# A two-half causal softmax attention on eight cores: the order of its matmuls, maxima, exponentials and weighted sums

**Trace summary.** The page is one execution under the profiler, slowest core; times in us unless marked ns, Lnnn a source line. Parts: engine busy times, 40 slices in busy tenths (PEclk is TensorE's granted clock), DMA queues, the critical chain, the costliest instruction groups (busy, mean ns, idle before and its releaser), DMA issues.

```text
span 362.8 us, 6327 instructions; the slowest of 8 cores (360.4 to 362.8 us)
## 1 busy us (share of the span) xinstructions
PE 344.8 (95%) x2086; PEld 257.0 (71%) x2086; DVE 260.8 (72%) x659; ACT 208.2 (57%) x446; POOL 182.4 (50%) x211
## 2 busy tenths in 40 slices
PE   7999999999999999999999999999899899988986
PEld 7876878777777878778777767766765565644655
DVE  3796886787696777776786798877765586772763
ACT  1697776466655565676466667374234547473553
POOL 3378476547666448466638677564210425232520
PEclk9999999999999999999999999999999899999998
DMA  7981102005402001000000000007300000000002
GB/s 161 294 252 42 59 0 52 24 0 150 147 0 74 0 0 60 1 1 2 2 0 0 3 0 2 2 1 218 102 0 0 1 2 0 3 1 0 2 2 58
DMA packets 9381, 15.57 MB, mean 43 GB/s; under 512 B 2563, under 2 KB 6276, under 8 KB 9222
## 3 DMA queue, kind: packets, MB, share of 16 engines
q1 hardware_dynamic: 8806, 14.92, 14.4%
q10 hardware_dynamic: 544, 0.26, 0.2%
HBM read 14.65 MB, written 0.52 MB: 42 GB/s over the span
## 4 chain that ended last, share of the span: by engine, by line
PE 77%; DVE 11%; ACT 4%; issue 4%; POOL 1%; DMA 1%; SPq 0%; DVEq 0%; POOLq 0%; ACTq 0%
PE proj L1004 16%; PE ps_w L1115 12%; PE ps_o L1076 7%; PE ps_s L1055 7%; PE ps_o L1070 7%; PE ps_u L1089 5%; PE ps_y_c L2098 2%; PE ps_f_c L2030 2%; PE ps_b_c L2074 2%; PE ps_f_c L2010 2%; DVE qT L592 1%; DMA x_sb<-in_x 1%; DVE max_scrap_c L1787 1%; PE ps_f_c L2041 1%; DVE qT L614 1%
## 5 line engine op out<-in xcount | busy, mean ns | idle before, releaser
L920 POOL TENSOR_TENSOR swapped<-swapped,sin_sb 128x512 f32<-128x512 f32 x40 | 53.2, 1335 | 36.5 <-ACT swapped L796 36.5
L944 POOL TENSOR_TENSOR v_dec_lo<-v_dec,v_dec_hi 128x512 fp32r<-128x512 f32 x28 | 36.3, 1296 | 37.4 <-ACT v_dec_hi L831 37.0
L1004 PE MATMUL proj<-xnT_hi,wkq_hi 128*128 128x512 f32 x74 | 43.2, 584 | 0.1
L934 POOL TENSOR_TENSOR q_dec<-qT,outer_sb 128x512 f32<-128x512 f32 x28 | 41.0, 1463 | 4.1 <-DVE qT L592 2.5
L795 ACT ACTIVATE swapped<-proj 64x512 f32<-64x512 f32 x37 | 22.0, 596 | 25.3 <-PE proj L1004 25.2
L820 ACT ACTIVATE v_dec<-v_rows,vdecay_sb 128x128 f32<-128x128 f32 x112 | 35.6, 389 | 0.3
L840 ACT ACTIVATE oT_hi<-ps_o 128x512 fp32r<-128x512 f32 x28 | 16.7, 595 | 32.6 <-PE ps_o L1076 32.6
L592 DVE TENSOR_TENSOR qT<-qT,swapped 128x512 f32<-128x512 f32 x32 | 32.9, 1048 | 1.5 <-POOL swapped L920 1.4
L1055 PE MATMUL ps_s<-qT,kT 128*128 128x512 f32 x64 | 33.3, 602 | 0.7 <-DVE qT L592 0.6
L634 DVE TENSOR_TENSOR oT_lo<-ps_o,oT_hi 128x512 fp32r<-128x512 f32 x28 | 19.3, 690 | 18.9 <-ACT oT_hi L840 18.9
L1076 PE MATMUL ps_o<-scores,v_rows 128*128 128x512 f32 x64 | 32.8, 594 | 0.0
(11 more groups left out here) (330 smaller groups left out, 864.5 us busy)
## 6 DMA issues: line engine op xcount, KB each, us to landing
raw_wo<-in_wo SPq DMA_DIRECT2D x4, 512.0 KB, 4.0
w<-in_w SPq DMA_DIRECT2D x2, 1024.0 KB
raw_kq<-in_wkq SPq DMA_DIRECT2D x3, 640.0 KB, 4.3
x_sb<-in_x SPq DMA_DIRECT2D x4, 256.0 KB, 6.5
rope_c<-in_a_rope SPq DMA_DIRECT2D x1, 1024.0 KB, 8.2
decay_sb<-in_decay SPq DMA_DIRECT2D x1, 768.0 KB, 11.2
outer_sb<-in_outer SPq DMA_DIRECT2D x1, 768.0 KB, 14.2
sel_in_c<-in_a_sel SPq DMA_DIRECT2D x1, 768.0 KB, 7.8
```

What stands on the lines that cost most here:

```text
L920: nc.gpsimd.tensor_tensor(swapped[:, r % NSWAP, :], swapped[:, r % NSWAP, :], sin[:, f * HALF:(f + 1) * HALF], ALU.mult)\
L934: nc.gpsimd.tensor_tensor(q_dec[:, s % 2, :, :], qT[:, f, :, i * P:(i + 1) * P], outer[:, g * GROUP:(g + 1) * GROUP, :], ALU.mult).then_in ...
L944: nc.gpsimd.tensor_tensor(v_dec_lo[:, n % 2, :], v_dec[:, n % 2, :], v_dec_hi[:, n % 2, :].bitcast(F32), ALU.subtract)\
L1004: last = nc.tensor.matmul(dst, lhs(k, a), rhs(k, b), start=i == 0, stop=i == len(PRODUCTS) - 1)
```

**Old kernel.**

| | us |
|---|---|
| median of 3 runs | 364.91 (364.24 to 365.44) |
| the profiled execution, time | 364.54 |
| its span, slowest core | 362.8 |
| TensorE busy | 344.8 (95%) |
| VectorE busy | 260.8 (72%) |
| ScalarE busy | 208.2 (57%) |
| GpSimd busy | 182.4 (50%) |

**Task.**

```python
# x: (4, 1024, 256) after a layer norm; 16 query heads, 4 key and value heads, of 16 channels
q = _rope((x @ Wq + bq) by heads)
k = _rope((x @ Wk + bk) by heads)
v = (x @ Wv + bv) by heads
scores = einsum(q, k) / sqrt(d)
att = softmax(where(tril, scores, -inf))
y = einsum(att, v)      # the einsum sums over the 4 query heads of a group
x = x + y @ Wo + bo
```

**Patch.** The step-by-step schedule is replaced by one written order of tokens. A token is a kind, a first index and a second; M tokens stand for two maxima pieces (one of each head), E for two exponential pieces, A for one group of four weighted sums, S for taking a unit's sums, H for the high part of the second half's rotation, B for the bias, R for the router's roots, C for its counts. Maxima pieces alternate between the two heads. The waits of TensorE on kinds K, Q, Z, M, U and O are stated for the new order.

```diff
-MAX_PIECES = [[(h, i, s0, min(s0 + SPAN, (i + 1) * P)) for h in (HP * p, HP * p + 1) for i in range(f * ST, (f + 1) * ST)
-               for s0 in range(0, (i + 1) * P, SPAN)] for f, p in UNITS]
+MAX_PIECES = [[(h, i, s0, min(s0 + SPAN, (i + 1) * P)) for i in range(f * ST, (f + 1) * ST) for s0 in range(0, (i + 1) * P, SPAN)
+               for h in (HP * p, HP * p + 1)] for f, p in UNITS]
...
-def schedule():
...
-    steps[-1] += [("X", 0, k) for k in range(DK)] + [("P", 0, ab) for ab in range(2)] + [("X", 1, k) for k in range(DK)]
-    steps[-1] += [("V", 0, 0)] + [("K", 0, h) for h in range(2)] + [("Q", 0, 0)] + [("K", 0, h) for h in range(2, 4)] + maxima[0]
-    steps[-1] += [("Q", 0, 1), ("P", 1, 0), ("Z", 0, 0), ("P", 1, 1)]
-    spread(maxima[1], 0, 4)
-    spread([("K", 1, 0), ("K", 1, 1), ("Q", 1, 0)], 3, 5)
-    steps[5] += [("Z", 0, 1)]
-    spread(maxima[2], 5, 14)
-    steps[8] += [("V", 1, 0)]
-    spread([("K", 1, 2), ("K", 1, 3), ("Q", 1, 1)], 11, 14)
-    steps[14] += [("Z", 1, 0)]
-    spread(maxima[3], 15, 29)
-    steps[30] += [("Z", 1, 1)]
...
+ORDER = [(token[0], int(token[1]), int(token[2:])) for token in """
+    X00 X01 P00 P01 X10 X11 V00 P10 K00 Q00 P11 K01 K03 Q01 H10 M00 M01 M02 V10 M03
+    K02 K11 M10 Q10 M11 Z00 M12 K10 M13 E00 K13 M20 E01 Z01 E02 M21 M22 M23 A00 E03
+    M24 E04 M25 Q11 E05 M26 K12 M27 A01 S00 M30 E06 Z10 E07 B00 A02 M31 M32 E08 A03
+    M33 E09 M34 M35 S01 E010 Y00 E011 M36 E012 Y01 E013 M37 A04 U00 E014 Z11 E015 A05 E016
+    O00 O01 E017 A06 A07 S02 E018 E019 Y10 R00 E020 A08 E021 W00 W01 E022 A09 E023 C00 A010
+    A011 S03 Y11 U10 O10 O11 W10 W11
+    """.split()]
...
                 if kind == "K":
-                    if b == 0:
-                        pe.wait_ge(w.ready, w.READY)
-                        pe.wait_ge(lo_ready[a], 1)
...
+                if kind in "KQZ":
+                    pe.wait_ge(lo_ready[a], 1)
...
-            for m in range(-1, NE + 1):
-                if m == NE:
-                    value_quad(NQUADS - 1)
-                    add_x(0)
-                for slot in SCHEDULE[m]:
+            for kind, a, b in ORDER:
+                slot = (kind, a, b)
+                if kind == "M":
+                    for k in range(HP):
+                        fill((kind, a, HP * b + k))
+                elif slot in SLOT_NO:
                     fill(slot)
...
+                if kind == "E":
+                    for m in range(HP * b, HP * b + HP):
+                        exp_piece(m)
+                if kind == "A":
+                    value_quad(b)
+                    if b == NQUADS - 1:
+                        add_x(0)
...
-                if 0 <= m < NE:
-                    exp_piece(m)
-                if m >= LAG and m % QUAD == LAG % QUAD:
-                    value_quad(m // QUAD - 1)
```

More of the change, by code:

```diff
@@ L1510 @@
 NQUADS = NE // QUAD
-RING, LAG = 3 * QUAD, 6
+RING = 3 * QUAD
 SCORE_BANKS = 3
@@ L1557 @@
-SCHEDULE = schedule()
-RING_SLOTS = [s for m in range(-1, NE + 1) for s in SCHEDULE[m]]
+ORDER = [(token[0], int(token[1]), int(token[2:])) for token in """
[6 more added lines that the diff above has]
+    """.split()]
@@ L1559, with slots_of_token, taken_with @@
+def slots_of_token(kind, a, b):
+    return [(kind, a, HP * b + i) for i in range(HP)] if kind == "M" else [(kind, a, b)]
+RING_SLOTS = [slot for token in ORDER if token[0] in "XPVKQMZYUOW" for slot in slots_of_token(*token)]
 SLOT_NO = {s: n for n, s in enumerate(RING_SLOTS)}
 BY_ACT, NBANKS = "XKQZUW", 4
-SUMS_AT = [min(last + LAG - 1, NE) for last in LAST_OF]
 def taken_before(slot, by_act):
     return sum((s[0] in BY_ACT) == by_act for s in RING_SLOTS[:SLOT_NO[slot]])
+def taken_with(slots, by_act):
+    return max(taken_before(slot, by_act) for slot in slots) + 1
@@ L1780, in maximum @@
                 dve.wait_ge(ring_filled, SLOT_NO[slot] + 1)
+                if (u, n) == (0, 0):
+                    dve.wait_ge(w.ready, w.READY)
                 dst, src = w.part_max[:, h, i, s0 // SPAN:s0 // SPAN + 1], ps_f[SLOT_NO[slot] % NBANKS][:, 0:s1 - s0]
@@ L1835, in _ @@
             layernorm(1, range(ST // 2))
-            for m in range(-1, NE + 1):
[L1837 to L1858, removed]
+            for kind, a, b in ORDER:
+                if kind == "P":
+                    if (a, b) == (0, 1):
+                        layernorm(1, range(ST // 2, ST))
+                    rotate(a, b)
+                if kind == "V":
+                    dve.wait_ge(w.ready, w.READY)
+                    values(a)
+                if kind == "M":
+                    for k in range(HP):
+                        maximum(a, HP * b + k)
+                if kind == "Y":
+                    normalise(a, b)
+                if kind == "O" and a == 0:
+                    add_output(b)
+                    dve.wait_ge(ring_dve, taken_before((kind, a, b), False) + 1)
+                    router.statistics(dve, b, dot_scraps)
+                if kind == "O" and a == 1:
+                    slot = (kind, a, b)
+                    dve.wait_ge(ring_filled, SLOT_NO[slot] + 1)
+                    router.statistics(dve, 2 + b, dot_scraps, [ps_f[SLOT_NO[slot] % NBANKS][:, n * D:(n + 1) * D] for n in range(2)])
+                if kind == "C":
                     count(0)
@@ L1888, in _ @@
             pool.wait_ge(w.weights_in, w.WEIGHTS * 16)
[L1889 to L1893, removed]
+            for kind, a, b in ORDER:
+                if (kind, a, b) == ("P", 1, 1):
+                    rotate_second_half()
+                if kind == "E":
+                    for m in range(HP * b, HP * b + HP):
+                        if DIAGONAL[m]:
+                            mask(m)
+                if kind == "B":
+                    add_bias(0)
+                    add_bias(1)
+                if kind == "R":
                     for i in range(2):
@@ L1896, in _ @@
                         router.weigh(pool, i)
-                if DIAGONAL[m]:
-                    mask(m)
             for i in range(2, 4):
@@ L1952, in _ @@
             act.wait_ge(w.weights_in, w.WEIGHTS * 16)
[L1953 to L1956, removed]
-                for slot in SCHEDULE[m]:
[L1958 to L1967, removed]
-                    high(1)
-                if 0 <= m < NE:
-                    exponential(m)
+            for kind, a, b in ORDER:
+                slot = (kind, a, b)
+                if slot == ("K", 0, 0):
+                    high(0)
+                if slot == ("W", 1, 0):
+                    take_x(0)
+                if kind in BY_ACT:
+                    take(slot)
+                if slot == ("W", 1, 0):
+                    router.compare_ahead(act, 2, weights_row, ahead[2])
+                    router.less_ahead(act, 2, ahead[2])
+                if kind == "H":
+                    high(1)
+                if kind == "S":
+                    take_sums(b)
+                if kind == "E":
+                    for m in range(HP * b, HP * b + HP):
+                        exponential(m)
             take_x(1)
@@ L2028, in fill @@
                     if n == 0:
-                        pe.wait_ge(ring_act, taken_before(("Q", f, p), True) + 1)
+                        pe.wait_ge(ring_act, taken_with([("Q", f, p)] + [("K", f, h) for h in range(HP * p, HP * p + HP)], True))
                     last = nc.tensor.matmul(dst[:, 0:s1 - s0], qT_front[:, p, i * P:(i + 1) * P], kT[:, h, s0:s1], start=True, stop=True)
@@ L2043, in fill @@
                 if kind == "U":
-                    pe.wait_ge(ring_dve, taken_before(("Y", a, HP - 1), False) + 1)
+                    pe.wait_ge(ring_dve, taken_with([("Y", a, p) for p in range(HP)], False))
                     for i in range(2):
@@ L2048, in fill @@
                 if kind == "O":
-                    if b == 0:
-                        pe.wait_ge(ring_act, taken_before(("U", a, 0), True) + 1)
+                    pe.wait_ge(ring_act, taken_before(("U", a, 0), True) + 1)
                     up = b * CKV
@@ L2107, in _ @@
             pe.wait_ge(w.ready, w.READY)
-            for m in range(-1, NE + 1):
-                if m == NE:
-                    value_quad(NQUADS - 1)
-                    add_x(0)
-                for slot in SCHEDULE[m]:
-                    fill(slot)
[L2114 to L2119, removed]
-                    exp_piece(m)
-                if m >= LAG and m % QUAD == LAG % QUAD:
-                    value_quad(m // QUAD - 1)
+            for kind, a, b in ORDER:
+                slot = (kind, a, b)
+                if kind == "M":
+                    for k in range(HP):
+                        fill((kind, a, HP * b + k))
+                elif slot in SLOT_NO:
+                    fill(slot)
+                if kind == "E":
+                    for m in range(HP * b, HP * b + HP):
+                        exp_piece(m)
[3 more added lines that the diff above has]
+                        add_x(0)
```

(5 more changed lines are left out.)

**Forecast.** No single engine was full in the attention; TensorE, VectorE and ScalarE waited for each other in turn. Terms -8.3 - 1 + 4, about 5 us gained, took 364.9 to 360.0 us, range 356.0 to 364.0.

**Outcome.** Run time went down by 2.5%.

| | before | after |
|---|---|---|
| median, us | 364.91 (364.24 to 365.44) | 355.57 (355.13 to 356.15) |
| ratio of after to before, 95% interval | | 0.9746 (0.9725 to 0.9767) |
| profiled execution: time; span | 364.54; 362.8 | 356.15; 354.4 |
| TensorE busy | 344.8 us (95%) | 340.2 us (96%) |
| VectorE busy | 260.8 us | 260.0 us |

The kernel is 9.3 us faster, 0.4 us beyond the low end of the forecast range. Now and then an execution shows a lower clock on one half of the chip and a longer time; such executions are left out of every median given here. In the two profiled executions the span fell by 8.4 us: the attention is 9.1 us shorter on the slowest core, it begins 0.8 us later there, and what comes behind it keeps its length (362.8 - 336.8 = 26.0 us before, 354.4 - 328.5 = 25.9 us after). So the whole gain lies in the attention.

The account below looks back on a forecast made before the run.

Parts of the forecast that it names:

- The first exponential at 285.5 us, a loss of 4 us: Softmax attention: work moved ahead delays the first exponential from 281.5 to about 285.5 us, costing ScalarE 4 us.
- ScalarE gets back its 8.3 us nearly whole: Full-width exponentials' 8.3 us wait for scores almost all recovered, as third and fourth units no longer stand at seams.
- the slow stretch 1 us more: Attention stretch at lowered TensorE clock: the new order gives back about 1 us there.
- The two sums agreed, 5 and 5.6 us: Net gain of about 5 us said to agree with 5.6 us from TensorE's gaps and slow clock in four attention stretches.
- The slow clock: Second of four attention stretches: TensorE's granted clock averages 0.72, worth 1.7 us; about 1 us expected back.
- Projections ahead of the first maxima: Second half's projections, ahead of the first exponential, with maxima two units ahead, let third and fourth units run without standing still.
- The other side, 367 us: VectorE's block of two units' maxima starves ScalarE, later maxima stay late: 4 us paid, 2 back; chance of slower 0.11.

**Why the prediction fell short.**

The prediction had the direction and the delay of the first exponential right and the size wrong: 5 us forecast, 9.3 us measured, just outside its range of 356 to 364 us.

**The main cause, shown.** The kernel got faster because the maxima of the third and fourth units are ready earlier, so that the engines' queues stand less at them. That they are is the work of several moves together: the projections, values, K and Q of the second half and the second unit's maxima stand in the time ahead of the later first exponential. Each engine takes its list in order, so when the Z of a unit (the step that folds minus its maxima into the queries) waits for that unit's maxima, the scores of the next maxima behind it wait too, and VectorE then has nothing to take. Before, VectorE waited 11.8 us for scores; after, 4.1 us (slowest cores). Counted from the start of the attention on cores at full clock, the third unit's maxima were ready at 34.6 us instead of 37.9, the fourth's at 46.9 instead of 53.1, and the last exponential's scores started at 59.7 instead of 67.7. With the second unit's maxima alone put back among the first exponentials the kernel took 359.28 us instead of 355.57; with nine of the sixteen pairs of the third and fourth units' maxima put back by one or two pairs of exponentials, 359.81 us. So they are worth 3.7 and 4.2 us, of which 3.4 and 3.0 us remain at full clock. The order of the last unit's output products and router work is worth 2.0 us (357.59 us with it put back). These costs are not shares of the gain, since each run changes the waits that the others have too: with the second unit's maxima put back, the third and fourth units' were ready 3.5 and 3.4 us later as well. That run also moved the start of the third unit's maxima, so how its cost is shared between the two units was not separated.

**The first exponential at 285.5 us, a loss of 4 us.** It came at 285.7 us, 4.4 us later. This term is the step that failed: the sum took the whole late start off the gain as ScalarE's loss, and set nothing against it. But 1.9 us of ScalarE's own copies were done in that time, and so was work of TensorE and VectorE that had stood behind it, the second unit's maxima and the second half's values, K and Q, which then no longer held up what follows. ScalarE did not set the end by its work: it was idle 20.9 of the 50.0 us between first and last exponential. The stretch was forecast 9.3 us shorter (8.3 and 1) and became 13.0 us shorter: 1.9 us of copies moved out, 10.1 us less idle time, and 1.0 us of records that overlap more. Less the 4.4 us of delay, the last exponential's scores came 8.5 us earlier, where the sum had 5.3 us. The 3.2 us between them are, to rounding, the 1.9 us of copies charged as a loss and 1.8 us more waiting removed than forecast (11.1 against 9.3), less 0.4 us of later start.

**ScalarE gets back its 8.3 us nearly whole, the slow stretch 1 us more.** That ScalarE's waiting fell by about as much as forecast was partly luck. The full-width exponentials, the only ones counted, got back 4.3 us (8.3 to 4.0), half of that; the three smaller forms, which were not counted, got back 5.4 us (8.0 to 2.6).

**The two sums agreed, 5 and 5.6 us.** The prediction took comfort in a second sum, TensorE's idle time in four windows and what its slow clock cost there. It was a floor, not an estimate, since a matmul that is held up in the pipeline is recorded as busy. On cores at full clock TensorE's records leave 6.6 us idle in the attention before and 1.8 us after, 4.8 us less, while the attention is 7.9 us shorter; the rest is in the records themselves, 67.3 us before and 64.2 us after for the same matmuls (382 and 381 records). The chain of waits had 25.1 us outside TensorE in the attention before and 12.4 us after; it would have shown that more than 5 us was open, though not how much an order gives back. The Trainium skill, "Perfetto Trace Analysis", section "Identifying the Most-Contended Engine", says that matmul busy share is no good measure of how near a kernel is to its limit. The traces agree: the busy share was 95% before and 96% after, for an attention 9.1 us shorter.

**The slow clock.** The stretch at 0.72 is gone, as forecast. It was worth 1.2 us, by cores of one execution before: 73.9 us of attention on one that showed 1.00 in that stretch and 75.1 us on one that showed 0.72. The four cores that fell (0, 1, 3 and 7) are 1.2 to 1.4 us longer than the four that did not. The remaining 7.9 us (73.9 to 66.0) come without any change of the clock.

**Projections ahead of the first maxima.** The prediction counted the second half's projections, moved ahead, beside the maxima as equals. They removed a wait of the second half's K for the rotation on GpSimd (done at 285.5 us before, 278.2 us after), but moved alone they took the kernel from 364.44 to 363.06 us, 1.4 us: taken out from behind the first maxima, they left a gap of 1.6 us there, with a lower clock behind it on six of the eight cores. At full clock all through they gave 1.8 us. They pay in full only with something else put in their place; in the new order the second unit's maxima and the second half's values stand there.

**The other side, 367 us,** with ScalarE starved behind a block of maxima and the later maxima still late, did not come: after, VectorE waited only 0.4 us for the scores of the full-width maxima.

**What to carry to other kernels.**

Where several engines walk one list in order, look for the result that the busiest queue waits at, and ask what would have to run earlier so that it is there; a later start of another engine costs less than its length if the time before it is filled with work that stood behind it (here 4.4 us later at the start and 8.5 us earlier at the end). Idle time between the records of a pipelined engine is a floor for what a reordering can give; the pieces of the chain of waits that are not the limiting engine's show how much more is open. When a move that should help is tried alone and gives little, see what wait took the place of the one removed: here the router's work out of the chain gave nothing (365.13 us against 364.44), and the projections ahead opened a gap of 1.6 us elsewhere.

**What the runs showed of the hardware.**

TensorE's granted clock went to its lower level behind short waits, and not on every core. In the kernel before, core 7 shows 0.72 over 285 to 291 us behind idle time of 1.39 us, and full-width K and Q matmuls started every 0.43 us there instead of 0.23 us, while core 4, in the same order, shows 1.00. In the run with the second unit's maxima put back among the first exponentials, core 5 shows 0.86 and 0.85 in two stretches and core 4 shows 1.00 in both, for a wait of about the same 1.3 us, and their attentions took 70.4 and 69.4 us. The Trainium skill, "TensorE: Matmul & The Clock Gate", section "What's actually happening", has the two levels of 1.2 and 2.4 GHz; the spacings of 0.43 and 0.23 us agree, standing in nearly that ratio. Its section "Loop structure matters more than you think" counts a VectorE copy out of PSUM as harmless to the clock where the next matmuls follow at once; here they could not follow, and in three of the changed orders waits for VectorE of 1.3 to 1.6 us stood ahead of the fall on some cores.

The cost of a wait is thus more than its length when the clock falls behind it. With the router's work of the first half alone put back into the kernel after, TensorE stood 3.4 us for it, the clock then averaged 0.54 over 321 to 327 us, and the kernel was 6.8 us slower. With the projections alone moved ahead, the attention took 72.0 us on a core that stayed at 1.00 and 74.1 us on one that showed 0.66 and 0.77 in two stretches of 6 us.
